# 128-token tiles behind the attention, a router product in column tiles, V's bias through WO once, and a new order of the program, in a gated cross-attention layer with a dense FFN

## What was changed

- Attention stays in batches of 112 tokens. Behind it, from WO on, tokens are taken in 28 tiles of 128 instead of 32 of 112, and the FFN in 14 groups of 256 tokens instead of 16 of 224. `n2` writes its columns into a ring ANT of 256 columns (in one or two parts), and `wo` takes a tile as soon as the batches that fill it are there. X is loaded a second time, in tiles, into X1 (`tl`), to which the bias is added.
- The router (`rt`) keeps WR, padded to 32 columns, as the standing operand, in plain float32; the 256 tokens move. Its four products go to four column tiles of one bank, ACT copies the bank to RL, and `ru` turns it by two 128 x 128 transposes.
- V's bias is left out of V. It goes once through WO (`bv`, `bw`) into BO. DVE's addition for each part of V becomes a copy.
- B2 times the weights is added by DVE (`rw.8`), where POOL did it in two operations per batch.
- At the start twelve matmuls on zeros are issued (`wm`), the stores and loads of the first Q are shared between the SP and ACT queues (`qa`, `qm`), and the first K product begins before the low parts are there.
- The pipeline of steps is replaced by one flat list of all stages (PROGRAM), in a new order.

```diff
...
+TILE = 128
+NT = NB * SQ // TILE
+NG = NT // 2
+GTOK = 2 * TILE
...
+PROGRAM = words("""
+   ld.0 zp ld.1 ld.2 ld.3 zw ld.5 zi lw.0 wm@0 wm@1 ld.4 ld.6 wm@2 wm@3 zq wm@4 wm@5 wm@6 ld.7 cl@1 wm@7 zr wm@8 zh
+   wm@9 l1@0 wm@10 wm@11 xn@0 wq zo xl@2 zy xt@0 cx qs@0 tg wk q.0@0 wv q.1@0 qa ql@0 k.0@0 k.1@0 v.0@0 v.1@0 ct@1
+   kd.1@0 l1@1 xn@1 v.2@0 cl@2 wl qs@1 ka.0@0 l1@2 qm xt@1 q.0@1 xn@2 on.0 q.1@1 s.0@0 s.1@0 v.0@1 s.2@0 zv v.1@1
...
+def ant_parts(b):
+
+    first, parts = SQ * b % GTOK, []
+    if first + SQ <= GTOK:
+        return [(first, 0, SQ)]
+    return [(first, 0, GTOK - first), (0, GTOK - first, SQ)]
...
+        ANT = sb("ANT", [128, DC, GTOK])
...
+        X1 = sb("X1", [TILE, XS, 2, D])
...
+        def stack_q(engine, p, hh):
+
+            for first, step, part in ((DH * hh, 1, 0), (32 + 2 * DH * hh, 2, 0), (33 + 2 * DH * hh, 2, 1)):
+                engine.dma_start(QS[first:first + step * DH:step, p % 2, hh, :, :].rearrange(
+                                     "r (p c) n -> r p (c n)", c=DC).bitcast(F32),
+                                 QD[part, hh].rearrange("(p r) n -> r p n", p=4)).then_inc(qs_loaded, 16)
...
+                        sp.wait_ge(qs_next_zeroed, 1)
+                    for hh in range(2):
+                        if n or hh == 0:
...
+                if op == "xl":
+
+                    held(sp, sp_passed, (xn_done, GB * (n if n > 2 else 1)))
+                    sp.dma_start(x_rows(n), x[GB * n:GB * (n + 1)].rearrange("j q d -> q j d")).then_inc(x_loaded, 16)
+                if op == "tl":
+
+                    held(sp, sp_passed, (out_stored[n % XS], 16 * (n // XS)))
+                    if n == 2:
+                        sp.wait_ge(xn_done, 2 * GB)
+                    sp.dma_start(X1[:, n % XS, :, :], x_tokens[n]).then_inc(x1_loaded[n % XS], 16)
+                if op == "ol":
+
+                    held(sp, sp_passed, (y_done, 2 * (n + 1)))
+                    sp.dma_start(out_tokens[n], X1[:, n % XS, :, :]).then_inc(out_stored[n % XS], 16)
...
+                if op == "xb":
...
+                    held(pool, pool_passed, (x1_loaded[n % XS], 16 * (n // XS + 1)))
+                    pool.tensor_tensor(X1[:, n % XS, :, :], X1[:, n % XS, :, :],
+                                       BO[:, :].unsqueeze(1).to_broadcast([TILE, 2, D]), ALU.add).then_inc(xb_done, 1)
...
+                if op == "qa":
+
+                    act.wait_ge(qlo_done, DC)
+                    for hh in range(2):
+                        store_q(act, 1, hh)
+                if op == "qm":
+
+                    act.wait_ge(qhi_stored, 32)
+                    act.wait_ge(qlo_stored, 32)
+                    act.wait_ge(qs_low_zeroed, 1)
+                    act.wait_ge(qs_high_zeroed, 1)
+                    stack_q(act, 0, 1)
...
+                if op == "n2":
+
+                    act.wait_ge(an_turned, n + 1)
+                    freed = -(-(SQ * (n + 1) - GTOK) // TILE)
+                    if past(freed):
+                        act.wait_ge(wo_ready, freed)
+                    turned = TR[:, 0:DC * SQ].rearrange("p (c q) -> p c q", c=DC)
+                    for first, q, end in ant_parts(n):
+                        act.activation(ANT[:, :, first:first + end - q], turned[:, :, q:end], ACT.Copy).then_inc(ant_done, 1)
...
+                if op == "rt":
+                    act.wait_ge(lg_ready, n + 1)
+                    if n:
+                        act.wait_ge(lg_turned, n)
+                    act.activation(RL[:, :], bank[:, 0:GTOK], ACT.Copy).then_inc(rl_done, 1)
...
+                if op == "bv":
+
+                    dve.wait_ge(rest_loaded, 16 * N_REST)
+                    dve.tensor_copy(ANT[:, :, 0:TILE],
+                                    BV[:, :].unsqueeze(2).to_broadcast([128, DC, TILE])).then_inc(bv_spread, 1)
+                if op == "bw":
+                    dve.wait_ge(bw_ready, 1)
+                    dve.tensor_tensor(BO[:, :], bank[:, 0:D], BO[:, :], ALU.add).then_inc(bvo_done, 1)
...
+                if op == "v":
...
+                    dve.tensor_copy(VA[:, n % RING, i, :, 0:DH],
+                                    bank[0:KN, 0:D].rearrange("p (h d) -> p h d", h=NH)).then_inc(v_done, 1)
...
+                if op == "wo":
+
+                    g, t = n // 2, n % 2
+                    dve.wait_ge(wo_ready, n + 1)
+                    dve.wait_ge(xb_done, g + 1)
+                    x1 = X1[:, g % XS, t, :]
+                    dve.scalar_tensor_tensor(out=x1, in0=bank[:, 0:D], scalar=TG[:, 0:1], in1=x1, op0=ALU.mult,
+                                             op1=ALU.add).then_inc(x1_done, 1)
...
+                if op == "ru":
+
+                    dve.wait_ge(lg_turned, n + 1)
+                    dve.tensor_reduce(LG[:, :, :],
+                                      TR[:, 0:GTOK].rearrange("p (t h e) -> p t e h", t=2, e=NE),
+                                      AX.X, ALU.add).then_inc(lg_done, 1)
...
+                    if i == 8:
+                        dve.wait_ge(wt_done, n + 1)
+                        for t in range(2):
+                            rows = X1[:, n % XS, t, :]
+                            dve.scalar_tensor_tensor(out=rows, in0=B2[:, :], scalar=WT[:, t:t + 1], in1=rows,
+                                                     op0=ALU.mult, op1=ALU.add).then_inc(x1b_done, 1)
...
+                if op == "wm":
+
+                    if n == 0:
+                        pe.wait_ge(blank_done, 1)
+                    pe.matmul(T_BANK[1][:, 0:DC * GTOK], XT[0][:, 0, 0:128], XT[0][:, :, :].rearrange("p c n -> p (c n)"),
+                              start=True, stop=True)
...
+                if op == "wo":
+                    take(p, x1_done, n + 1)
+                    pe.wait_ge(ant_done, ANT_PARTS[(TILE * (n + 1) - 1) // SQ + 1])
+                    if n == 0:
+                        pe.wait_ge(rest_loaded, 16 * N_REST)
+                    t = n % 2
+                    for c in range(DC):
+                        mm = pe.matmul(P_BANK[p][:, 0:D], ANT[:, c, t * TILE:(t + 1) * TILE], WO[:, c, :],
+                                       start=(c == 0), stop=(c == DC - 1))
+                    mm.then_inc(wo_ready, 1)
...
+                if op == "k":
...
+                        pe.wait_ge(wk_split, 1)
+                        pe.wait_ge(ct_hi_done, 1)
+                        for k, (a, w, c) in enumerate(((0, 0, 0), (0, 0, 1), (1, 0, 0), (1, 0, 1), (0, 1, 0), (0, 1, 1))):
+                            if k == 2:
+                                pe.wait_ge(wk_split, 2)
+                            if k == 4:
+                                pe.wait_ge(ct_lo_done, 1)
+                            mm = pe.matmul(P_BANK[p][:, 0:SKP], WK[a][:, c, 0:128], CT[w][:, 0, c, :],
...
+                if op == "up":
...
+                    pe.wait_ge(x2tlo_done, n + 1)
+                    exact(P_BANK[p][:, 0:GTOK], lambda part, c: W1[part][:, c, i * 128:(i + 1) * 128],
+                          lambda part, c: XT[part][:, c, :]).then_inc(up_ready, 1)
+                if op == "rt":
+
+                    take(p, rl_done, n + 1)
+                    pe.wait_ge(x2tlo_done, n + 1)
+                    if n == 0:
+                        pe.wait_ge(wr_split, 2)
+                    for m, (kc, part) in enumerate((kc, part) for kc in range(DC) for part in XT):
+                        mm = pe.matmul(P_BANK[p][32 * m:32 * (m + 1), 0:GTOK],
+                                       WR2[:, kc, :, :].rearrange("p h e -> p (h e)"), part[:, kc, :].bitcast(F32),
+                                       start=True, stop=True)
+                    mm.then_inc(lg_ready, 1)
+                if op == "ru":
+                    take("TR", lg_done, n + 1)
+                    pe.wait_ge(rl_done, n + 1)
+                    for t in range(2):
+                        mm = pe.transpose(TR[:, t * TILE:(t + 1) * TILE], RL[:, t * TILE:(t + 1) * TILE], IDENT[:, :])
+                    mm.then_inc(lg_turned, 1)
...
+                    mm = exact(P_BANK[p][:, 0:D], lambda part, c: HT[part][:, c, i * TILE:(i + 1) * TILE],
+                               lambda part, c: W2[part][:, c, :],
+                               range(0, FC // 2) if op == "dh" else range(FC // 2, FC), last=FC - 1)
...
```

More of the change, by code:

```diff
@@ L51, with words @@
 W_PART = 512
[L54 removed]
+TILE = 128
+NT = NB * SQ // TILE
+NG = NT // 2
+GTOK = 2 * TILE
+XS = 3
+LASTG = NG - 1
+def words(text):
     out = []
     for word in text.split():
[L58 removed]
+        word, _, n = word.partition("@")
         name, _, i = word.partition(".")
[L60 removed]
+        out.append((name, int(i or 0), int(n or 0)))
     return out
[L71 to L78, removed]
@@ L126, in bank_plan @@
+""")
 def bank_plan():
     plan, last, kept = {}, 1, {}
[L129 to L140, removed]
+    for word in PROGRAM:
+        op, i, _ = word
+        if op == "dn":
+            plan[word] = kept.pop(i)
```

(154 more changed lines are left out.)

1237 lines of the change are left out of this document (584 added, 653 removed).

## The computation

```
def attention(q, ctx):                         # q: 32 x 112 x 256, ctx: 32 x 375 x 256
    qh, kh, vh = heads(q @ wq + bq), heads(ctx @ wk + bk), heads(ctx @ wv + bv)
    attn = softmax(einsum('bhqd,bhkd->bhqk', qh, kh) / sqrt(16))
    return merge(einsum('bhqk,bhkd->bhqd', attn, vh)) @ wo + bo

def ffn(x):                                    # 3584 tokens, one by one
    p, i = top_k(softmax(x @ router_w), 2)
    weight = sum(p / sum(p))
    return (gelu(x @ w1 + b1) @ w2 + b2) * weight

x = x + tanh(g_xattn) * attention(layernorm(x), ctx)
x = x + tanh(g_ffn) * ffn(layernorm(x))
```

## Where the time went without the edit

| what | value |
|---|---|
| time, median of 3 runs | 711.66 us (711.57 to 711.83) |
| span of the profiled execution | 1105.9 us |
| mean granted TensorE clock in the profiled execution | 0.556 of full |
| granted clock by slice | 0.77 from 0 to 20 us, 0.55 to 0.56 in every later stretch read |
| PE busy | 1088.8 us (98%) |
| PEld, DVE, ACT, POOL busy | 972.5, 526.6, 408.3, 329.7 us |
| PE busy in 0:20, 20:40, 40:60 us | 8.80, 18.80, 19.66 us |

### Its profile

One profiled execution on the slowest core, in us unless ns is written; L12 is line 12 of the kernel. 1 busy time (PEld: TensorE's weight loads), 2 busy tenths in 40 slices (PEclk: granted clock), 3 DMA queues, 4 the chain that ended last, 5 costly groups with the idle time before them and its releaser, 6 DMA issues.

```text
span 1105.9 us, 20672 instructions
## 1 busy us (share of the span) xinstructions
PE 1088.8 (98%) x7648; PEld 972.5 (88%) x7648; DVE 526.6 (48%) x1299; ACT 408.3 (37%) x797; POOL 329.7 (30%) x474
## 2 busy tenths in 40 slices
PE   5999999999999999999999999999999999999998
PEld 5787988989899898998989889898998989988888
DVE  5764554545445454454544545455454544544422
ACT  2243443423334243342433334234343333424332
POOL 3733521322323242241422404223132332212241
PEclk7555555555555555555555555555555555555555
DMA  6645231222312123131231403324122231200000
GB/s 189 187 124 140 78 99 31 74 69 74 99 52 71 52 74 99 52 95 28 74 98 52 117 14 83 82 64 110 42 61 70 74 99 52 63 24 10 2 10 17
DMA packets 47797, 80.27 MB, mean 73 GB/s; under 512 B 10997, under 2 KB 30802, under 8 KB 47698
## 3 DMA queue, kind: packets, MB, share of 16 engines
q1 hardware_dynamic: 47378, 78.18, 26.4%
q10 hardware_dynamic: 320, 0.77, 0.3%
HBM read 30.49 MB, written 11.01 MB: 38 GB/s over the span
## 4 chain that ended last, share of the span: by engine, by line
PE 97%; SPq 1%; DVE 1%; DMA 0%; POOL 0%; issue 0%; ACT 0%; POOLq 0%
PE P L951 48%; PE S L980 13%; PE OT L1010 12%; PE T L992 12%; PE P L1036 4%; PE TR L1019 2%; PE TR L1095 2%; PE TR L1026 1%; PE TR L1078 1%; PE TR L1063 1%; SPq L430 1%; PE TR L966 1%; DMA CTRAW<-in_ctxT 0%; DVE NEGM L783 0%; POOL CT_LO L591 0%
## 5 line engine op out<-in xcount | busy, mean ns | idle before, releaser
L783 DVE TENSOR_REDUCE NEGM<-S 112x1 f32<-112x375 f32 x512 | 272.3, 542 | 186.5 <-PE S L980 181.9
L703 ACT ACTIVATE PROBS<-T 125x448 f32<-125x448 f32 x384 | 204.2, 543 | 208.1 <-PE T L992 199.7
L980 PE MATMUL S<-KS,QS 96*112 96x376 f32 x512 | 239.6, 484 | 1.7 <-DVE NEGM L783 1.7
L992 PE MATMUL T<-QS,KS 98*125 98x224 f32 x768 | 209.1, 376 | 0.0
L992 PEld LDWEIGHTS T<-QS,KS 98*125 98x125 f32 x768 | 169.6, 244 | 22.9 <-issue 7.1
L1010 PE MATMUL OT<-PROBS,VA 125*17 125x112 f32 x3072 | 140.1, 364 | 0.0
L980 PEld LDWEIGHTS S<-KS,QS 96*112 96x112 f32 x512 | 118.3, 239 | 19.1 <-issue 10.2
L1010 PEld LDWEIGHTS OT<-PROBS,VA 125*17 125x17 f32 x3072 | 107.4, 128 | 21.0 <-issue 9.3
L606 POOL CAST HT_HI<-HG 128x224 fp32r<-128x224 f32 x124 | 45.9, 370 | 256.5 <-ACT HG L729 255.1
L729 ACT ACTIVATE HG<-P,B 128x224 f32<-128x224 f32 x128 | 57.3, 447 | 123.2 <-PE P L951 123.2
L951 PE MATMUL P<-W_HI,HT_LO 128*112 128x256 f32 x256 | 98.9, 386 | 0.0
(11 more groups left out here) (112 smaller groups left out, 1817.5 us busy)
## 6 DMA issues: line engine op xcount, KB each, us to landing
KS<-KHI SPq DMA_DIRECT2D x124, 188.0 KB, 3.0
KS<-KLO SPq DMA_DIRECT2D x128, 94.0 KB, 2.7
CTRAW<-in_ctxT SPq DMA_DIRECT2D x32, 375.0 KB, 3.3
QS<-q_parts SPq DMA_DIRECT2D x96, 112.0 KB, 3.1
X<-in_x SPq DMA_DIRECT2D x16, 224.0 KB, 3.6
q_parts<-QHI SPq DMA_DIRECT2D x32, 112.0 KB, 2.3
q_parts<-QLO SPq DMA_DIRECT2D x32, 112.0 KB, 2.3
out_y<-X SPq DMA_DIRECT2D x16, 224.0 KB, 3.5
```

The source lines that it names most:

```text
L703: act.activation(PT[0:KN, k, pp * 4 * SQ:(pp + 1) * 4 * SQ], T_BANK[i % 2][0:KN, 0:4 * SQ], ACT.Exp, scale=SCALE).then_inc(exp_done, 1)
L783: dve.tensor_reduce(NEGM[:, b.par, col:col + 1], S_BANK[i % 2][0:SQ, 0:SK], AX.X, ALU.max, negate=True).then_inc(max_done, 1)
L980: pe.matmul(S_BANK[i % 2][0:SQ, 0:SKP], QS[0:96, b.gpar, i % 2, i // 2, b.j * SQ:(b.j + 1) * SQ], KS[0:96, b.ring, i // 2, :], start=True, ...
L992: mm = pe.matmul(T_BANK[i % 2][0:KN, r * 2 * SQ:(r + 1) * 2 * SQ], KS[0:98, prv.ring, pair, k * KN:(k + 1) * KN], QS[0:98, prv.gpar, :, pa ...
```

## A guess before measuring

TensorE was taken to bound the kernel: 24 us less work at the profile's clock, or 15 us timed, plus 3 to 4 us from the fill and 3 us from the order, gave 690 us from 711.66, range 675 to 708.

## On the chip

Slower: a run takes 1.7% more time than it did.

The changed kernel takes 725.4 us (median of 4 runs, 721.9 to 726.7) against 711.8 us (4 runs, 711.6 to 712.3): the ratio is 1.0166, 95% interval 1.0120 to 1.0212. It is slower by 1.7%, 12 us by the ratio and 13.7 by the medians, where 690 us were forecast, and outside the forecast range.

The account below looks back on a forecast made before the run.

Parts of the forecast that it names:

- TensorE bounds the kernel: Whole kernel before: TensorE busy for 98% of the profiled span, DVE for 48%, so less TensorE work was counted as less time.
- Up to 107 us of waits or low clock: Kernel before: PE's 1088.8 us scale to about 605 at full clock, leaving up to 107 of 711.66 us hidden.
- The new order: Whole stage list: it can shorten the hidden waits or lengthen them; counted as 3 us of gain.
- The work saved: TensorE's products together: 24 us less of the profile's 1105.9, or 15 us timed.
- The down product: FFN down product: 768 matmuls of 256 columns become 672; 96 at 0.20 us save 19.2 us at the profile's clock.
- Two terms: Up product: same columns, about no change; router: 17.4 us before, 16.8 us after, counted as no change.
- the router's four products side by side with their transposes: Router: four products some 0.8 us together if column tiles run side by side, two transposes some 0.4; 14 times 1.2 us.
- The fill: Kernel's start: Q's transfers on two queues and the earlier first K should give 3 to 4 us.
- The way to the other side: Full clock: bank and exponent waits, router and 256-token groups add 2 us in each of 14 groups; about 717 us; slower 0.12.

## Afterwards

### Why the prediction was wrong

**The main cause.** The new list with the new tiles no longer feeds TensorE without a break, and that costs more than the saved work. At the full clock the changed kernel spends 24.3 us less of TensorE's work, and loses 39.5 us more to waits and to the low clock (81.3 us against 41.8, from start-to-start times of both traces). The waits lie everywhere: 7 us up to batch 4, 10 us from there to batch 10, 15.5 us in the steady part up to batch 28, where the kernel before loses 1.3 us by this count, and 7 us behind. The old text had an exact period of two batches, in which TensorE was fed without a hole (100.00 of 100 us busy, weight loads 97 us); the new list with groups of 256 tokens has none (busy 99.2 us, weight loads 94 us in the same window, and 94.7 and 87 in the worst). Where TensorE ran dry between 100 and 600 us, it waited 0.8 us for VectorE before, and after 6.1 us for VectorE, 2.2 for ScalarE and 0.9 for others; the rest of the loss there doesn't show as idle time.

**What was shown of the parts.**

- Table loads: 84 instead of 32 of 1.283 us. With all but one taken away (Tanh for Gelu) the changed kernel fell from 725.4 to 717.6 us, by 1.0%; the kernel before fell by 0.5% with the same edit. So the 52 loads more are about 4 us of the 12 by these ratios and 7 by the medians, with intervals that reach from next to nothing to 9 us. They can cost far more: 52 loads added to the kernel before between exponentials took 41 us.
- VectorE: the addition of the second bias B2, times the weights, moved there. Left out in 13 of 14 groups, it gave 3 us (722.1 us), with an interval that overlaps that of the changed kernel. TensorE's waits for VectorE between 100 and 600 us fell from 6.1 to 4.5 us.
- With the router put back as it was the changed kernel took 724.8 us, without the warm-up matmuls 726.3: nothing that can be told from 725.4.
- The low clock took part in it. TensorE stood at the lower level (1.2 GHz) for 27.3 us of the changed kernel's span and 6.8 us of the other; the work that stood in these stretches, which is what they cost, is 12.8 and 3.1 us. It follows the waits: in the changed kernel it begins at 10.7 us, behind 2.7 us of idle, and with 52 loads more in the kernel before low stretches came up all along the kernel where behind the fill there had been none. The Trainium skill tells of such a loop of waits and low clock (TensorE: Matmul & The Clock Gate, "HAM oscillation — how this bites in real kernels"); the traces agree that waits bring low stretches. There DMA waits drive it, here they are waits for other engines.

**What stays open.** With one load left the changed kernel still loses 31.7 us more than the kernel before. With B2's addition left out some 3 us go, and what is left lies in the new list and the grid of 128 tokens together; the runs don't part them. With Tanh for Gelu, where TensorE runs dry between 100 and 600 us it waits for VectorE, 6.6 of 6.9 us; what makes VectorE late there isn't shown. The old order with the new work took 760.8 us, so the new list is the better one of these two for this work, and a list with fewer changes of table took 770.0 us. Old tiles in the new list weren't tried, nor was an order with a period of 16 batches and 7 groups.

**The steps of the prediction.**

- "TensorE bounds the kernel": right for the kernel before, 97% busy at the full clock. But the conclusion that less work of TensorE is less time failed, because it needs every other engine to keep up in the new order as in the old one: 24.3 us of work went and 39.5 us of lost time came. This is the step that decided.
- Up to 107 us of waits or low clock were taken to be hidden in the kernel before, from busy time scaled by the clock. The trace at the full clock shows 41.8 us lost, 29 of them in the fill. There was next to nothing to gain in the steady part, and much to lose. Busy time doesn't scale with the clock: it was 1088.8 us at 0.556 and 687.0 us at 0.995.
- The new order was counted as a gain of 3 us. No gain came: 39.5 us more are lost by order and content together, and 31.7 still with the table loads gone. The low-clock trace could hardly warn of it: TensorE was idle there for 17 us in all, and VectorE's maxima waited 182 us for TensorE, where at the full clock they waited 55. The table loads could be counted from the diff, though: the words `up` between words `st`.
- The work saved was put at 15 us of the timed run and is 24.3. The down product was nearly right (19.2 us at the low clock times 0.64 is 12.3; measured 11.3). Two terms were taken as nothing: a product of 224 columns costs 0.111 us and one of 256 0.118, so 96 products less are 5.9 us; and the router's four products side by side with their transposes cost 4 us less in all than the old form (a group's four products take 0.43 us from the first start to the next work, so the column tiles did run side by side).
- The fill was to gain 3 to 4 us. It gave none that shows at batch 4: the first score product starts at 29.0 us in place of 29.3, in spite of two queues, and that of batch 4 at 91.8 in place of 88.5, with 4 us less of work done by then, so that 7 us more are lost.
- The way to the other side named waits for banks and exponents, the router's bank and its trip over ScalarE, and 2 us of waiting for each of 14 groups, 717 us in all. More waiting was right, and its size too small: 39.5 us are 2.8 for each. The named places were right only in part: the router's form made no difference in the time, and between 100 and 600 us 6.1 of 9.2 us were waits for VectorE.

### What to carry to other kernels

When one engine is busy for all of a steady period, its work saved is time saved only if the new order feeds it as well; before counting the saving, ask what the lost time is now, and take that from a trace at the clock of the timed runs. In an ordered list for several engines, count what an order adds on its own: here each pair of neighbours of different table sets on ScalarE. A load costs little where the engine has slack (1 to 3 us for 31 of them) and 0.79 of its 1.283 us where the bounding engine waits for the next exponential, the low clock that the waits bring included, so price it by an added one in that place, and price a regrouping by all engines that it makes wait.

### What the runs showed of the hardware

- Waits cost twice. Adding 66.7 us of table loads to ScalarE cost 41 us, and about 20 us of that was work in stretches at the lower clock (23.0 against 3.1 us). Behind the fill these stretches came only with the added loads, and the longest idle time of TensorE there was 1.8 us.
- A trace can lie at another clock than the timed runs: the same kernel spanned 1105.9 us at 0.556 and 707.6 us at 0.995. The mean times of the rows of VectorE and ScalarE were the same in both (NEGM 542 and 541 ns, PROBS 543 and 541 ns); those of TensorE were not (S 484 and 356 ns).
- Twelve matmuls on zeros ahead of the fill changed neither the time (726.3 and 725.4 us) nor the time of the first score product (29.4 and 29.0 us).
